# Layer of attention, scan, attention and experts: B and C projected beside the decay, other norms, and probabilities times values in four 64x64 tiles

### What does this kernel compute?

```python
x = x + scan(attention_a(x))                   # stream b works on the output of stream a
x = x + experts(attention_c(x))
# attention: layernorm, 16 query heads of 64, ONE key and value head of 64, a null key/value,
#   a bias per head (a: a table; c: from relative positions), causal mask, softmax, Wo, layernorm
#   c also: q = l2norm(q) * q_scale; k = l2norm(k) * k_scale; scores * 8
# scan: xn = rmsnorm(x) * w; x_in, z = split(xn @ in_proj_w); x_in = silu(x_in)
a_mod = sigmoid(x_in @ A_proj_w + A_proj_b)    # 512 -> 512, the decay
B_in, C_in = x_in @ B_proj_w, x_in @ C_proj_w  # 512 -> 16 each
#   h = a_mod * sigmoid(A_base) * h + B_in * x_in;  y = sum(h * C_in), over the 64 tokens
#   residual + ((y + D * x_in) * silu(z)) @ out_proj_w
# experts: 8 experts of 256 -> 256, each token takes the one with the largest gate
y_all = jnp.einsum('td,edh->eth', xt, expert_w) + expert_b[:, None, :]
out = jnp.einsum('te,eth->th', onehot, y_all)
```

### Which lines change?

B and C are no longer a step of their own (12 products of 32 columns): the decay projection is cut into two halves of 256 columns, and B rides on the first, C on the second (12 products of 272 columns each, and the bias product of each). The key norm of stream c is taken per token by ScalarE's accumulation instead of a 128x128 product with a mask, and keys are transposed after scaling. The query norm goes as eight products of 32 output rows, stationary and moving operands swapped, followed by a copy and a transpose. The expert bias goes as one fp32r product over 40 rows (high and low part) instead of fp32 over 8. Probabilities times values goes as four 64x64 products instead of two 128x128 ones, after a one-column product of 32 rows; the second sequence of a tile has each pair of heads swapped in K, the bias and the query norms, so that the two row halves write different banks; ScalarE then moves four parts of 64 partitions instead of two of 128. A copy of x1 and one of the keys on VectorE are gone. All ORDER and TURNS tables are new (PE's is shown in part); the largest lag stays 5.

```diff
-    parts["pair"] = half[:, [0, DH]] * 1.0
+    pair = np.zeros((P, 2, 32))
+    pair[:, 0, 0:2] = pair[:, 1, 2:4] = half[:, [0, DH]]
+    parts["pairs"] = pair.reshape(P, 64)
...
 ORDER = {
     "pe": """
-        a.q0@1 b.xt@2 c.ct@4 b.out@3 c.lg@4 b.x@2 b.z@2 c.oT@4 c.ex0@4 a.q1@1 a.S0@1 b.xiT@2
-        c.xt@3 a.S1@1 c.kv@3 c.ex1@4 c.ks@3 c.q0@3 c.q1@3 b.a@2 c.ex2@4 c.qs@3 c.S0@3 c.S1@3
-        b.bc@2 a.PT0@1 a.PT1@1 c.ex3@4 a.xt@0 b.gt@2 b.E0@2 a.O0@1 a.O1@1 b.E1@2 b.E2@2 b.E3@2
-        b.G@2 a.kv@0 a.W@1 b.m0@2 b.m1@2 c.PT0@3 c.PT1@3 b.m2@2 c.O0@3 c.O1@3 b.m3@2 c.eb@4
-        c.W@3 b.yT@2""",
+        c.ex3@5 a.kv@1 c.PT0@4 c.PT1@4 b.m2@3 c.O@4 b.m3@3 a.q0@1 b.xt@2 c.W@4 c.eb@5 b.x@2 b.yT@3
+        c.ct@4 b.z@2 c.lg@4 b.out@3 c.oT@4 c.ex0@4 a.q1@1 a.S0@1 a.S1@1 c.xt@3 b.xiT@2 c.kv@3 c.q0@3
+        c.q1@3 b.a0@2 c.kT@3 b.a1@2 c.qs@3 c.ex1@4 c.qt@3 c.S0@3 c.S1@3 a.PT0@1 a.xt@0 a.PT1@1
...
+        b.gt@2 b.E0@2 b.E1@2 a.O@1 b.E2@2 b.E3@2 c.ex2@4 b.G@2 a.W@1 b.m0@2 b.m1@2""",
     "act": """
...
-            X.V = sb(f"{s}_V", [P, BT, P])
+            X.V = sb(f"{s}_V", [P, BT, DH])
...
-        w_a = parts("w_a", [P, KE, E2])
-        w_bc = parts("w_bc", [P, KE, 2 * NST])
+        w_abc = parts("w_abc", [P, KE, 2, D + NST])
...
-                        pe.matmul(bank("kv")[:, 0:P], X.wkk[:, k, :, :], X.xnT[:, k, :],
-                                  start=k == 0, stop=k == KD - 1)
+                        if s == "a":
+                            pe.matmul(bank("kv")[:, 0:P], X.wkk[:, k, :, :], X.xnT[:, k, :],
+                                      start=k == 0, stop=k == KD - 1)
+                        else:
+                            pe.matmul(bank("kv")[:, 0:DH], X.xnT[:, k, :], X.wkk[:, k, 0, :],
+                                      start=k == 0, stop=k == KD - 1)
...
-                def ks(t):
-                    pe.wait_ge(*banks.free(f"{s}.ks", t))
-                    pe.wait_ge(*act.at("ksq", t))
-                    pe.matmul(bank("ks")[:, 0:P], const("halves"), ksq[:, :], start=True, stop=True)\
-                      .then_inc(p.done("ks"), 1)
+                def kT(t):
+                    pe.wait_ge(*banks.free(f"{s}.kT", t))
+                    pe.wait_ge(*act.at("kn", t))
+                    pe.transpose(bank("kT")[:, 0:P], kn[:, :, :], ident).then_inc(p.done("kT"), 1)
...
-                    for hp in range(HP):
-                        mm = pe.matmul(bank("qs")[:, 2 * hp:2 * hp + 2], qsq[:, hp, :], const("pair"),
-                                       start=True, stop=True)
+                    for r in range(2):
+                        for c in range(4):
+                            mm = pe.matmul(bank("qs")[32 * c:32 * (c + 1), 0:P], const("pairs")[:, 32 * r:32 * (r + 1)],
+                                           qsq[:, 4 * r + c, :], start=r == 0, stop=r == 1)
                     mm.then_inc(p.done("qs"), 1)
+
+                def qt(t):
+                    pe.wait_ge(*banks.free(f"{s}.qt", t))
+                    pe.wait_ge(*dve.at("qs", t))
+                    pe.transpose(bank("qt")[:, 0:P], qss[:, :], ident).then_inc(p.done("qt"), 1)
...
-                def PV(b):
-                    def run(t):
-                        pe.wait_ge(*banks.free(f"{s}.O{b}", t))
-                        if b == 0:
-                            pe.wait_ge(*dve.at("V1", t))
-                            pe.wait_ge(*act.at("PT1", t))
-                        pe.matmul(bank(f"O{b}")[:, :], X.V[:, b, :], X.PT[:, :, b * S:(b + 1) * S],
-                                  start=True, stop=True).then_inc(p.done(f"O{b}"), 1)
-                    return run
+                def PV(t):
+                    pe.wait_ge(*banks.free(f"{s}.O0", t))
+                    pe.wait_ge(*banks.free(f"{s}.O1", t))
+                    pe.wait_ge(*dve.at("V", t))
+                    pe.wait_ge(*act.at("PT1", t))
+                    pe.matmul(bank("O0")[0:DH, 0:1], X.V[0:32, 0, :], X.PT[0:32, 0, 0:1], start=True, stop=True)
+                    for b in range(BT):
+                        for half in range(2):
+                            rows, side = slice(half * S, (half + 1) * S), half if b == 0 else 1 - half
+                            mm = pe.matmul(bank(f"O{half}")[side * DH:(side + 1) * DH, :], X.V[rows, b, :],
+                                           X.PT[rows, :, b * S:(b + 1) * S], start=True, stop=True)
+                    mm.then_inc(p.done("O"), 1)
...
-                def a(t):
-                    pe.wait_ge(*banks.free("b.a", t))
-                    pe.wait_ge(*dve.at("xl", t))
-                    for k in range(KE):
-                        product(banks["b.a"][:, :], xiT, [w[:, k, :] for w in w_a], k, k == 0, False)
-                    pe.matmul(banks["b.a"][:, :], bias_ones[:, :], a_bias_parts[:, :], start=False, stop=True)\
-                      .then_inc(p.done("a"), 1)
-
-                def bc(t):
-                    pe.wait_ge(*banks.free("b.bc", t))
-                    for k in range(KE):
-                        mm = product(banks["b.bc"][:, 0:2 * NST], xiT, [w[:, k, :] for w in w_bc], k,
-                                     k == 0, k == KE - 1)
-                    mm.then_inc(p.done("bc"), 1)
+                def a(n):
+                    def run(t):
+                        bank = banks[f"b.a{n}"]
+                        pe.wait_ge(*banks.free(f"b.a{n}", t))
+                        if n == 0:
+                            pe.wait_ge(*dve.at("xl", t))
+                        for k in range(KE):
+                            product(bank[:, 0:D + NST], xiT, [w[:, k, n, :] for w in w_abc], k, k == 0, False)
+                        pe.matmul(bank[:, 0:D + NST], bias_ones[:, :], a_bias_parts[:, n, :], start=False, stop=True)\
+                          .then_inc(p.done(f"a{n}"), 1)
+                    return run
...
-                    pe.matmul(banks["c.eb"][:, 0:D], ohT[:, :], b_e[:, :], start=True, stop=True)\
+                    pe.matmul(banks["c.eb"][:, 0:D], ohT[:, :], b_e_parts[:, :], start=True, stop=True)\
...
-                    act.wait_ge(*p.at("ks", t - 1))
-                    act.activation(ksq[:, :], banks["c.kv"][:, 0:P], ACT.Square).then_inc(a.done("ksq"), 1)
+                    act.wait_ge(*p.at("kT", t - 1))
+                    act.activation(kn[:, 0, :], banks["c.kv"][:, 0:DH], ACT.Square, accum_out=kss[:, :])\
+                       .then_inc(a.done("ksq"), 1)
 
                 def kr_(t):
                     act.wait_ge(*dve.at("ks", t))
                     act.activation(kr_l[:, :], kss[:, :], ACT.Ln, scale=L2_SCALE).then_inc(a.done("kr_l"), 1)
                     act.wait_ge(*a.at("kr_l", t))
                     act.activation(kr[:, :], kr_l[:, :], ACT.Exp, scale=-0.5).then_inc(a.done("kr"), 1)
+                    act.wait_ge(*a.at("kr", t))
+                    act.activation(kn[:, :, :], banks["c.kv"][:, 0:DH].unsqueeze(1).broadcast_to([P, 2, DH]),
+                                   ACT.Copy, scale=kr[:, :]).then_inc(a.done("kn"), 1)
...
-                    act.wait_ge(*dve.at("qs", t))
-                    act.activation(qr_l[:, :], qss[:, :], ACT.Ln, scale=L2_SCALE).then_inc(a.done("qr_l"), 1)
+                    act.wait_ge(*p.at("qt", t))
+                    norms = banks["c.qt"][:, 0:P].rearrange("p (c m) -> p c m", c=4)[:, :, 0:4]
+                    act.activation(qr_l[:, :].rearrange("p (r c two) -> p r c two", r=2, c=4),
+                                   norms.rearrange("p c (r two) -> p r c two", r=2), ACT.Ln, scale=L2_SCALE)\
+                       .then_inc(a.done("qr_l"), 1)
                     act.wait_ge(*a.at("qr_l", t))
                     act.wait_ge(*dve.at("S1", t - 1))
-                    act.activation(qr[:, :], qr_l[:, :], ACT.Exp, scale=-0.5).then_inc(a.done("qr"), 1)
+                    for n, (part, heads, of) in enumerate(((slice(0, S), slice(0, H), slice(0, H)),
+                                                           (slice(S, P), slice(0, H, 2), slice(1, H, 2)),
+                                                           (slice(S, P), slice(1, H, 2), slice(0, H, 2)))):
+                        act.activation(qr[part, heads], qr_l[part, of], ACT.Exp, scale=-0.5)\
+                           .then_inc(a.done(f"qr{n}"), 1)
...
-                def PV(b):
-                    def run(t):
-                        act.wait_ge(*p.at(f"O{b}", t))
-                        act.activation(X.OT[:, :, b * S:(b + 1) * S],
-                                       banks[f"{s}.O{b}"][:, :].rearrange("p (h i) -> p h i", h=HP),
-                                       ACT.Identity, bias=nv_col[:, :]).then_inc(a.done(f"O{b}"), 1)
+                def PV(half):
+                    def run(t):
+                        act.wait_ge(*p.at("O", t))
+                        for b in range(BT):
+                            side = half if b == 0 else 1 - half
```

(156 more changed lines are left out.)

55 lines of the change are left out of this document (27 added, 28 removed), and 6 rows, old and new, of the table RESULTS.

### What did one profiled run look like?

One profiled execution on the slowest core, in us unless ns is written; L12 is line 12 of the kernel. 1 busy time (PEld: TensorE's weight loads), 2 busy tenths in 40 slices (PEclk: granted clock), 3 DMA queues, 4 the chain that ended last, 5 costly groups with the idle time before them and its releaser, 6 DMA issues.

```text
span 1919.7 us, 37680 instructions
## 1 busy us (share of the span) xinstructions
PE 1751.2 (91%) x11407; PEld 1373.9 (72%) x11407; DVE 1276.9 (67%) x2684; ACT 807.7 (42%) x1943; POOL 893.5 (47%) x552
## 2 busy tenths in 40 slices
PE   2378999999999999999999999999999999999875
PEld 1256777777777777777777777778777777787644
DVE  3555766777777667777776667777766677776542
ACT  1134344444444444444444444444444444444321
POOL 1025445555544445555444555554445555544341
PEclk9678999999999999999999999999999999999986
DMA  7110000000000000000000000000000000000000
GB/s 210 53 25 6 2 10 10 9 9 5 4 9 9 9 9 9 9 6 3 9 9 9 9 9 9 6 2 9 9 9 9 9 9 7 1 9 7 6 4 5
DMA packets 40185, 26.52 MB, mean 14 GB/s; under 512 B 19786, under 2 KB 38226, under 8 KB 40148
## 3 DMA queue, kind: packets, MB, share of 16 engines
q1 hardware_dynamic: 40148, 26.05, 5.4%
HBM read 21.33 MB, written 4.71 MB: 14 GB/s over the span
## 4 chain that ended last, share of the span: by engine, by line
PE 86%; DVE 4%; issue 3%; ACT 3%; POOL 2%; SPq 2%; DMA 0%; POOLq 0%; DVEq 0%; ACTq 0%
PE bank L715 12%; PE bank L661 12%; PE bank L618 8%; PE bank L620 7%; PE bank L619 7%; PE bank L683 6%; PE bank L795 6%; PE bank L707 4%; PE bank L696 3%; PE bank L810 3%; PE bank L671 3%; PE bank L784 3%; PE bank L644 2%; PE bank L639 2%; SPq L448 2%
## 5 line engine op out<-in xcount | busy, mean ns | idle before, releaser
L1543 POOL TENSOR_TENSOR a_prob<-a_prob,a_mask 128x1024 f32<-128x1024 f32 x32 | 76.2, 2382 | 264.5 <-DVE a_prob L1209 264.5
L1582 POOL TENSOR_TENSOR y<-y,u 128x512 f32<-128x512 f32 x128 | 162.4, 1269 | 54.1 <-DVE u L1331 49.1
L1331 DVE TENSOR_TENSOR u<-bank,Ef 128x512 f32<-128x512 f32 x128 | 88.5, 691 | 135.8 <-PE bank L795 135.8
L1529 POOL TENSOR_TENSOR c_prob<-c_qT 128x1024 f32<-128x1024 f32 x32 | 82.3, 2573 | 160.4 <-ACT c_qT L926 160.4
L1562 POOL TENSOR_TENSOR resid<-xres,a_c 128x256 f32<-128x256 f32 x32 | 23.6, 738 | 267.8 <-DVE x L1339 215.5
L661 PE MATMUL bank<-a_xnT,a_wq 128*128 128x128 f32 x1024 | 129.2, 281 | 10.2 <-DVE gate_w_lo L1417 10.2
L795 PE MATMUL bank<-u,Gm 128*128 128x512 f32 x256 | 130.9, 613 | 7.8 <-DVE Gm L1323 4.5
L661 PEld LDWEIGHTS bank<-a_xnT,a_wq 128*128 128x128 f32 x1024 | 126.0, 198 | 13.3 <-issue 10.4
L1574 POOL TENSOR_TENSOR u<-xe,Ef 128x512 f32<-128x512 f32 x96 | 122.8, 1294 | 0.0
L715 PE MATMUL bank<-c_wo,c_prob 128*128 128x256 f32 x512 | 121.4, 391 | 0.0
L715 PE MATMUL bank<-a_wo,a_prob 128*128 128x256 f32 x512 | 119.1, 386 | 1.7 <-ACT Ef L1050 1.7
(11 more groups left out here) (289 smaller groups left out, 4658.1 us busy)
## 6 DMA issues: line engine op xcount, KB each, us to landing
a_xin<-in_x SPq DMA_DIRECT2D x32, 128.0 KB, 2.6
xres<-in_x SPq DMA_DIRECT2D x32, 128.0 KB, 2.5
out<-acc SPq DMA_DIRECT2D x32, 128.0 KB, 1.7
a_wq<-in_L_cond_Wq SPq DMA_DIRECT2D x1, 1024.0 KB, 5.0
a_wo<-in_L_cond_Wo SPq DMA_DIRECT2D x1, 1024.0 KB, 7.0
c_wq<-in_L_cond_Wq SPq DMA_DIRECT2D x1, 1024.0 KB
c_wo<-in_L_cond_Wout SPq DMA_DIRECT2D x1, 1024.0 KB
u<-in_L_ffn_expert_w SPq DMA_DIRECT2D x3, 256.0 KB, 3.9
```

Of the source, the lines that this page charges most:

```text
L1331: dve.tensor_tensor(tm[l][:, :], banks[f"b.m{l}"][:, :], Ef[l][:, :], ALU.mult)\
L1529: pool.tensor_tensor(qsq[:, :, :], X.qT[:, :, :], X.qT[:, :, :], ALU.mult)\
L1582: pool.tensor_tensor(y[:, :], y[:, :], tm[l][:, :], ALU.add).then_inc(g.done(f"y{l}"), 1)
```

### What were the times without the change?

| what | value |
|---|---|
| time, median of 3 runs (lowest to highest) | 1923.5 us (1917.19 to 1925.61) |
| the profiled execution's own time / its span | 1921.49 us / 1919.7 us |
| busy: PE, PE weight loads | 1751.2 us (91%), 1373.9 us (72%) |
| busy: DVE, ACT, POOL | 1276.9 us (67%), 807.7 us (42%), 893.5 us (47%) |
| chain of waits that ended last, by engine | PE 86%, DVE 4%, issue 3%, ACT 3%, POOL 2% |
| one pass of the loop, between two starts of stream c's probabilities times values (timeline, 800.58 to 855.36 us) | 54.78 us |
| PE idle that the timeline marks in that pass | 1.03 us (before L632, for DVE L1317) and 0.18 us (before L784, for ACT L956) |
| granted PE clock, 600 to 1080 us | 1.00 |

### What did the forecast say?

TensorE, busy 91% of the span, was taken to bound the kernel; its terms saved about 3.0 us a pass, 96 us over 32 passes, less some 10 us for new waits, giving 1838 us, range 1790 to 1885 us.

### Did it help?

New time over old: 0.9643, so faster.

The changed kernel takes 1854.23 us (median of 4 runs, 1853.39 to 1855.63), the kernel before 1924.55 us in the same series: ratio 0.9643, 95% interval 0.9617 to 0.9668. That is 70 us less, inside the predicted range and 16 us above the predicted value.

The account below looks back on a forecast made before the run.

Parts of the forecast that it names:

- what leaves TensorE comes off the pass: Whole pass: TensorE, idle only about 1.2 of 54.78 us, sets its length, so savings count unless new waits open.
- Decay with B and C: Decay, B and C products on TensorE: 3.39 plus 1.36 us become about 4.0 us a pass, 0.75 saved.
- The expert bias: Expert bias product on TensorE: halves from 0.62 us, 0.3 us a pass saved.
- The key projection: Smaller key projection on TensorE: 0.15 us a pass saved.
- The query norm's products: Query norm on TensorE: sixteen records fall from 1.68 to about 0.9 us; norms together save 0.6 us a pass.
- the two transposes: New transposes for key and query norms on TensorE: together they eat 0.4 us of the norms' saving.
- the dropped key-norm product: Key norm on TensorE: the product no longer needed returns 0.2 us.
- Probabilities times values: Both attention streams: 1.72 us each falls to 0.86 plus about 0.25 if quadrants run side by side; 1.2 us saved.
- the one-column product: Ahead of probabilities times values: with the change of tile shape it adds about 0.25 us a stream.
- new waits: TensorE awaiting ScalarE and VectorE, above all before the key and query norms' transposes: some 10 us taken back in all.
- its way to a slower end: Norm round trips and ScalarE's four moves each stall TensorE 1 to 2 us a pass: about 1950 us; slower 0.06.

### Why was the prediction right, and where its sum was off?

**The main cause.** The kernel is a loop of 32 passes in which TensorE hardly ever waits, and the change takes work from TensorE: its own steps hold it 51.02 us a pass instead of 53.56, its marked idle time goes from 1.22 to 1.41, and the pass falls from 54.78 to 52.43 us. From the first to the last of the 32 tiles' second output projections that makes 71.7 us (1692.8 to 1621.1); filling the pipeline costs 1.6 and draining it 2.8 us more, and the spans differ by 67.4 us (1919.7 and 1852.3). The forecast was faster, by this mechanism, to 1838 us; 1854 came out. The old steps in the new order, or the new steps in the old order, were not run.

**That what leaves TensorE comes off the pass: right, as long as no other engine ends the wait.** With TensorE's idle time removed as well, by moving one VectorE step, the pass was 50.81 us with nothing marked idle, and the kernel took 1806.3 us. With B and C taken apart again in a kernel that still waited 0.61 us a pass for VectorE, the 0.7 us of added products cost 0.1 us: TensorE's time counts only where it is the last to be ready.

**The terms of the sum.** The forecast added up 3.0 us a pass that TensorE's steps would be shorter. Decay with B and C was put at 0.75 us saved and saved 0.73 (4.75 to 4.02). The expert bias, 0.3, saved 0.31. The key projection, 0.15, saved 0.08. The query norm's products, put at 0.9 on four column groups, took 0.58 instead of 1.77, and the two transposes 0.34 together, not 0.4; with the dropped key-norm product (0.22) the norms saved 1.07 of TensorE's time, not 0.6. Probabilities times values was put at 1.2 us for both streams; with two full tiles put back alone the pass grew by 0.54 us (52.43 to 52.97; 1863.5 us). The forecast took 1.72 us as the old cost in each stream, but that is the second attention's; the first's products held 1.32 in the kernel before (842.45 to 843.77 us). The eight records of the four tiles took 1.02 us where 0.86 was hoped for, the one-column product 0.17 to 0.20 where 0.25 was taken. The products and the sums behind them save 0.98, but the first attention's output projection then waits for ScalarE's four moves, and its neighbours lose a little: 0.44 goes back.

**The step that failed: TensorE's unchanged steps were taken to cost the same in a new order.** The changed steps save about 3.2 us a pass, TensorE's holding time fell by 2.54. The other 0.6 us is lost in steps that were not touched but stand beside others now. The largest of these losses are the scan's output projection, from 1.55 to 1.98 us, the transposes of the second attention's input, from 0.31 to 0.55, the scan's product of C and B, from 0.86 to 1.09, and the expert products, from 6.09 to 6.33; the gate's products gained 0.19, and some others a little. A part of a step's time is a lead-in that some neighbours hide: the gate's first product took 0.21 us to the next one's start behind the scan's output projection (811.66 to 811.87 us in the kernel before), and 0.03 behind 512-column products (839.19 to 839.22 in the changed one). Of the product of C and B it is the wait for ScalarE's moves behind it. For the others no order was tried by itself, so why each grew stays open.

**New waits.** The forecast took back 10 us for new waits, above all for the round trips that the key and query norms now make through ScalarE and VectorE, and its way to a slower end was that each of these stalls TensorE 1 to 2 us a pass. One of the two does: the query norm's, 1.41 us in every pass, 45 us over 32 passes. It was paid for by the old waits of 1.22 us, 39 us over 32 passes, that went with the old order and that the forecast left out: that the balance of 6 us came near the 10 was luck. Before the key norm's transpose no wait is marked. The wait is not the query norm's length: the copy takes 0.29 us. Ahead of it on VectorE stood the normalisation of the first attention's next tile, which took 1.99 us instead of 0.40 because it ran into a GpSimd instruction over 1024 columns and ended with it. With the copy moved ahead of it the pass got 0.70 us shorter (1832.1 us; ratio 0.9551 instead of 0.9643) and 0.61 us of the wait came back later in the pass; with the normalisation moved to where GpSimd is idle it took 0.41 us, all marked waits went, and the kernel was 48 us faster than the changed one (1806.3 us, ratio 0.9392). That hold-up agrees with the Trainium skill, page "SBUF — State Buffer", section "Who interferes with whom": VectorE's tensor_scalar can take a two-port form, and that and a GpSimd instruction shut each other out for a whole instruction. The trace has 1.99 us beside GpSimd's 1.97, and 0.41 without.

**The range** of 1790 to 1885 us held. The 16 us between forecast and result are roughly these: TensorE's holding time, 2.54 us a pass saved instead of 3.0 (15 us over 32 passes), and the 4 us at the two ends of the run, less 4 us at the waits (0.19 us a pass on balance where 0.31 was taken).

### What carries over to other kernels?

Where one in-order engine makes up the whole pass, sum its steps from start to next start before and after: what a change saves shows there, and so does what its new neighbours give back. A new wait in such a loop is best read on the engine that ends it: not the awaited instruction but the one in front of it may be the long one, and its length may come from a third engine. Before a step is moved or made shorter, see whether the engine that counts would otherwise have been waiting.

### What did the runs show of the hardware beyond this?

Four 64x64 fp32 products of 512 columns (eight records of 0.61 us) pass TensorE in 1.02 us, two 128x128 ones (four records of 0.59 us) in 1.72: 1.7 times as fast for the same values, and 1.4 times with the 0.2 us of the one-column product ahead. The Trainium skill, page "TensorEngine Tiling (Array Packing)", section "Key Properties", has the tiles independent and a drain at each change of mode; the trace agrees with the first, and a drain was not measured by itself here.

Products of 32 columns and of 8 columns cost the same 0.11 us of TensorE (836.55 to 837.91 us for twelve in the kernel before), and those of 272 columns 0.125 (801.12 to 802.00 for seven): 240 more columns added about 0.013 us.

With the old query norm in the new order the granted clock fell to 0.57 over a stretch of 4 us in 10 of 31 passes, that is, most of the stretch ran at 1.2 instead of 2.4 GHz, though the records show TensorE busy without a break; before it came 4 us of 272-column products, sixteen records of 2 columns and six products of 512. In the kernel before, where the same two-column products stand behind 512-column ones, the clock stayed at 1.00 from 190 to 1790 us. The cost was 1.6 us each time. The same products stand in the same order in the other 21 passes, most of which ran at 1.00 throughout: what picks the passes stays open.
